# Row weights that travel with the tokens, and a combination whose normalisation is spread over three engines

## The diff under test

Before, GpSimd scattered each token row with its destination in one extra column; now a second extra column carries the row's weight, made on GpSimd by powers from the difference of the two logits (a sigmoid). When ScalarE evicts an expert's output it does so in five pieces of 128 rows, each scaled by the weights of its rows, where one scaling by a constant covered all 640 before. So the combination only adds the two rows of a token, and the weighing on ScalarE and GpSimd, the sigmoid and its mask fall away. The statistics of a half are taken in three pieces in three successive steps, beginning at steps 10, 13, 16, 19, 22 and 27. GpSimd then adds epsilon, takes the power and makes the shift from the mean, and ScalarE standardises with scale and shift in three pieces, beginning at steps 14, 17, 20, 23 and 26. The last half is finished in two pairs of tiles by VectorE, straight from the accumulators, and stored in two transfers.

```diff
+            def row_weights(b):
+
+                done = 4 * b
+                steps = ((wexp[:], const[:, 0, :], gap[:, bass.ds(b * T, T)], ALU.pow),
+                         (wrec[:], wexp[:], ones32[:, 0:T], ALU.add),
+                         (wrec[:], wrec[:], const[:, 1, :], ALU.pow),
+                         (wrec[:], wrec[:], const[:, 2, :], ALU.mult))
+                pool.wait_ge(s_sel, b + 1)
+                hold(pool, s_ppass)
+                for i, (o, x, y, op) in enumerate(steps):
+                    pl.tensor_tensor(o, x, y, op).then_inc(s_pw, 1)
+                    pool.wait_ge(s_pw, done + i + 1)
+                    hold(pool, s_ppass)
+
             def scatter(b):
                 power(B + 3 * b + 2)
+                row_weights(b)
                 pool.wait_ge(s_xf, b + 1)
                 pool.wait_ge(s_slot, b + 1)
                 hold(pool, s_ppass)
                 for k in range(2):
                     own = dstf[:, k, bass.ds(b * T, T)]
                     pl.tensor_tensor(xfw[:, :, D], own, ones32[:, 0:T], ALU.mult).then_inc(s_mark, 1)
-                    pool.wait_ge(s_mark, 2 * b + k + 1)
+                    pl.tensor_tensor(xfw[:, :, D + 1], wrec[:], (ones32[:, 0:T], wexp[:])[k], ALU.mult).then_inc(s_mark, 1)
...
@@ -925,11 +964,13 @@
             scatter(B - 2)
             for k in range(3):
                 power(B + 3 * (B - 1) + k, slice(0, TH))
+            last_weights(0)
             scatter_last(0, 0)
             for k in range(2):
                 power(B + 3 * B + k, slice(TH, T))
             scatter_last(0, 1)
             power(B + 3 * B + 2, slice(TH, T))
+            last_weights(1)
             for k in range(2):
                 scatter_last(1, k)
...
@@ -948,15 +989,11 @@
 
             cc = Chain(pool, s_pc)
 
-            def weigh(n):
+            def pair_sum(n):
                 b, hf = divmod(n, NH)
                 tiles = slice(hf * TH, (hf + 1) * TH)
-                pool.wait_ge(s_wts, 1)
                 pool.wait_ge(s_y[n], 32)
                 first, second = (y[:, tiles, :] for y in ye[b])
-                w = wts[:, 1, b * T + hf * TH:b * T + (hf + 1) * TH, None].broadcast_to([P, TH, D])
-                cc.then(pl.tensor_tensor(second, second, w, ALU.mult))
-                pool.wait_ge(s_yw, n + 1)
                 cc.then(pl.tensor_tensor(first, first, second, ALU.add))
 
             def join(n):
@@ -976,17 +1013,35 @@
                 pool.wait_ge(s_fin, n + 1)
 
             def half_power(n):
-                power(4 * B + 3 + n, slice(n % NH * TH, (n % NH + 1) * TH))
-
-            weigh(0)
+                tiles = slice(n % NH * TH, (n % NH + 1) * TH)
+                pool.wait_ge(s_mv, n + 1)
+                cc.then(pl.tensor_tensor(vare[:, tiles], mv[:, tiles, 1], epsilon[:, tiles], ALU.add))
+                pl.tensor_tensor(rstd[:, tiles], vare[:, tiles], mhalf[:, tiles], ALU.pow).then_inc(s_rstd, 1)
+                pool.wait_ge(s_rstd, 4 * B + 3 + n + 1)
+                cc.then(pl.tensor_tensor(shift[:, tiles], mv[:, tiles, 0], rstd[:, tiles], ALU.mult))
+                pl.tensor_tensor(shift[:, tiles], shift[:, tiles], minus[:, tiles], ALU.mult).then_inc(s_shift, 1)
+
+            def final_power(q, tiles):
+                pool.wait_ge(s_var, 4 * B + 3 + q + 1)
+                pl.tensor_tensor(rstd[:, tiles], vare[:, tiles], mhalf[:, tiles], ALU.pow).then_inc(s_rstd, 1)
+
+            cc.then(pl.memset(epsilon[:], LN_EPS))
+            cc.then(pl.memset(minus[:], -1.0))
+            final = NH * B - 1
+            pair_sum(0)
             join(0)
-            for n in range(NH * B - 1):
-                weigh(n + 1)
+            for n in range(final):
+                if n + 1 < final:
+                    pair_sum(n + 1)
                 half_power(n)
-                if n + 1 < NH * B - 1:
+                if n + 1 == final - 1:
+                    pair_sum(final)
+                if n + 1 < final:
                     join(n + 1)
+                else:
+                    final_power(0, slice(TH, TH + TH // 2))
                 add(n)
-            half_power(NH * B - 1)
+            final_power(1, slice(TH + TH // 2, T))
 
 
         @block.scalar
...
@@ -1188,8 +1243,10 @@
             def store_out(e, par):
                 act.wait_ge(s_edn, e + 1)
                 act.wait_ge(s_eofree, e + 1)
-                scaled(eo[:, par, :, :].rearrange("p s d -> p (s d)"), psO[:, 0:CAP],
-                       1.0 / (WSCALE * HSCALE)).then_inc(s_ec, 1)
+                act.wait_ge(s_wtof, e + 1)
+                for s in range(ST):
+                    last = scaled(eo[:, par, s, :], psO[:, s * D:(s + 1) * D], wt_of[:, par, s:s + 1])
+                last.then_inc(s_ec, 1)
 
             def expert(e, i, par, more, ahead):
                 gates(e, par, range(AHEAD, 6))
...
@@ -1216,32 +1273,28 @@
             for par in range(2):
                 expert(E - 2 + par, E // 2 - 1, par, par == 0, False)
 
-            def weigh(n):
-
+            def sum_standardise(n, tiles=range(TH)):
                 b, hf = divmod(n, NH)
-                act.wait_ge(s_wts, 1)
-                act.wait_ge(s_y[n], 32)
-                for t in range(hf * TH, (hf + 1) * TH):
-                    row = ye[b][0][:, t, :]
-                    last = nc.scalar.activation(row, row, ACT.Copy, scale=wts[:, 0, b * T + t:b * T + t + 1])
-                last.then_inc(s_yw, 1)
-
-            def choice():
-                act.wait_ge(s_sel, B + 1)
-
-                for k, sign in enumerate((-1.0, 1.0)):
-                    last = nc.scalar.activation(wts[:, k, :], gap[:], ACT.Sigmoid, scale=sign)
-                last.then_inc(s_sig, 1)
+                if tiles[0] == 0:
+                    act.wait_ge(s_shift, n + 1)
+                for t in (hf * TH + i for i in tiles):
+                    last = nc.scalar.activation(fin[b][:, t, :], ye[b][0][:, t, :], ACT.Identity, bias=shift[:, t:t + 1],
+                                                scale=rstd[:, t:t + 1])
+                if tiles[-1] == TH - 1:
+                    last.then_inc(s_std, 1)
 
             late_hooks = [{SUMS_AT: [lambda: store_out(E - 1, 1)]},
                           {STORE_AT: [lambda: store_sums(2, 0)], CS + STORE_AT: [lambda: store_sums(2, 1)]}]
-            late_hooks[0][CHOICE_AT] = [choice]
-            for n, k in enumerate(WEIGH_AT):
-                late_hooks[k // (2 * CS)].setdefault(k % (2 * CS), []).append(lambda n=n: weigh(n))
+            for n, at in enumerate(STANDARDISE_AT):
+                for i, tiles in enumerate((range(0, 2), range(2, 3), range(3, 4))):
+                    k = at + i
+                    late_hooks[k // (2 * CS)].setdefault(k % (2 * CS), []).append(
+                        lambda n=n, tiles=tiles: sum_standardise(n, tiles))
             for b in range(2, B):
                 shared(b, late_hooks[b - 2])
             store_sums(3, 0)
-            store_sums(3, 1)
+            for n in range(len(STANDARDISE_AT), NH * B - 1):
+                sum_standardise(n)
 
 
         @block.tensor
...
@@ -1450,11 +1503,14 @@
                 for i in range(begun, done):
                     t, c = divmod(i, CS)
                     o, toks = psO[:, hf * HALF + t * P:hf * HALF + (t + 1) * P], slice(t * P, (t + 1) * P)
+                    if (b, hf) == (B - 1, NH - 1) and t >= TH // 2:
+                        o = psM[:, (t - TH // 2) * P:(t - TH // 2 + 1) * P]
                     w = slice(c * D, (c + 1) * D)
                     last = split_product(o, hS[:, hf, c, 0, toks], hS[:, hf, c, 1, toks], sw_hi[:, 2, w], sw_lo[:, 2, w],
                                          c == 0, c == CS - 1)
                 if done == TH * CS:
                     last.then_inc(s_dn, 1)
+                return last
 
             def shared(b, hooks, late=None):
                 for k in range(2 * CS):
...
@@ -1554,7 +1610,8 @@
             shared(2, {DOWN_AT: [lambda: expert_down(E - 1, 1)]})
             shared(3, {}, (2, 1))
             down(3, 0, LAST_TO[-1])
-            down(3, 1)
+            down(3, 1, 0, TH * CS // 2).then_inc(s_dn, 1)
+            down(3, 1, TH * CS // 2)
 
 
         @block.vector
...
@@ -1962,6 +2017,7 @@
 
                 dve.wait_ge(s_eTc, e + 1)
                 v.tensor_tensor(xgT[:, par, 1, :], psM[:, 0:CAP], xgT[:, par, 0, :], ALU.subtract).then_inc(s_eTl, 1)
+                v.tensor_scalar(wt_of[:, par, :], xg[:, par, :, D + 1], 1.0, None, ALU.mult).then_inc(s_wtof, 1)
                 v.tensor_scalar(dst_of[:, bass.ds(e * ST, ST)], xg[:, par, :, D], 0.0, None, ALU.add).then_inc(s_dstl, 1)
 
             def expert_hidden_lo(e, par, j):
...
@@ -2014,60 +2070,75 @@
                 b, hf = divmod(n, NH)
                 return ye[b][0][:, hf * TH:(hf + 1) * TH, :]
 
-            def sum_statistics(n):
+            def sum_statistics(n, piece):
                 tiles = range(n % NH * TH, (n % NH + 1) * TH)
```

(185 more changed lines are left out.)

## What the kernel has to compute

```python
x = x + layernorm(attention(layernorm(x)))          # 8 heads, relative bias
def ffn(x):                                         # x is layernorm(x)
    logits = rmsnorm(xf) @ router_w.T
    topk_p, topk_i = top_k(softmax(logits), 2)
    rw = topk_p / sum(topk_p)
    wdense = (one_hot(topk_i) * rw[..., None]).sum(1)
    ...                                             # up to 640 tokens an expert
    gate = silu(xg @ rg); up = xg @ ru
    eout = (gate * up) @ rd
    contrib = eout * (w * valid)[..., None]
    routed = zeros_like(xf).at[dispatch].add(contrib)
    shared = silu(x @ sg) * (x @ su) @ sd
    return shared + routed
x = x + layernorm(ffn(layernorm(x)))
```

## Where the time went without the edit

| what | value |
|---|---|
| time, median of 3 runs | 944.11 us (944.09 to 944.21) |
| the profiled execution's own time | 943.78 us |
| its span in the profile | 942.1 us |
| PE busy | 848.5 us (90%) |
| DVE busy | 722.0 us (77%) |
| ACT busy | 550.4 us (58%) |
| POOL busy | 271.1 us (29%) |

### Its profile

One profiled execution on the slowest core, in us unless ns is written; L12 is line 12 of the kernel. 1 busy time (PEld: TensorE's weight loads), 2 busy tenths in 40 slices (PEclk: granted clock), 3 DMA queues, 4 the chain that ended last, 5 costly groups with the idle time before them and its releaser, 6 DMA issues.

```text
span 942.1 us, 17616 instructions
## 1 busy us (share of the span) xinstructions
PE 848.5 (90%) x6275; PEld 417.9 (44%) x6275; DVE 722.0 (77%) x1688; ACT 550.4 (58%) x802; POOL 271.1 (29%) x276
## 2 busy tenths in 40 slices
PE   3679899999999999999899999999889999998863
PEld 1133344345334434434443443444346677764433
DVE  7987787776898788689588769862587778876993
ACT  6945446645645665564565555446545677767650
POOL 7310421001412062130215133025233024444763
PEclk9789999999999999999999999999889999999997
DMA  6500640110030040012003003000201123304211
GB/s 182 159 24 2 182 135 1 31 39 1 1 90 2 2 105 11 1 32 61 3 7 93 1 1 76 16 5 13 69 6 33 50 79 115 105 29 139 77 35 34
DMA packets 52746, 48.18 MB, mean 51 GB/s; under 512 B 5577, under 2 KB 41296, under 8 KB 52666
## 3 DMA queue, kind: packets, MB, share of 16 engines
q1 hardware_dynamic: 49338, 42.39, 16.5%
q0 software_dynamic: 3328, 4.73, 1.6%
HBM read 20.72 MB, written 16.02 MB: 39 GB/s over the span
## 4 chain that ended last, share of the span: by engine, by line
PE 62%; DVE 21%; issue 7%; ACT 4%; POOL 2%; DMA 2%; SPq 1%; DVEq 0%; ACTq 0%; POOLq 0%
PE psX L1358 11%; PE psX L1309 10%; PE psS L1384 9%; PE psS L1385 8%; DVE mxh L1704 5%; PE psS L1435 3%; DVE KL L1695 3%; PE psS L1436 2%; PE psS L1437 2%; DVE probs L1918 2%; DVE bst L1570 2%; PE psS L1387 2%; PE psX L1435 2%; PE psX L1437 2%; PE psX L1436 2%
## 5 line engine op out<-in xcount | busy, mean ns | idle before, releaser
L1704 DVE TENSOR_REDUCE mxh<-psX 128x1 f32<-128x512 f32 x496 | 321.4, 686 | 92.5 <-PE psX L1312 60.0
L1045 ACT ACTIVATE probs<-psS 128x1024 f32<-128x1024 f32 x256 | 260.4, 1025 | 204.1 <-PE psS L1387 152.5
L1384 PE MATMUL psS<-Q,K 128*128 128x512 f16 x512 | 194.7, 380 | 4.5 <-issue 3.6
L1309 PE MATMUL psX<-K,Q 128*128 128x512 f16 x496 | 181.0, 386 | 14.9 <-DVE mxh L1704 7.5
L1385 PE MATMUL psS<-Q,K 128*128 128x512 f16 x512 | 194.3, 380 | 0.0
L1358 PE MATMUL psX<-probs,V 128*32 128x512 f32 x1024 | 136.4, 605 | 0.1
L1309 PEld LDWEIGHTS psX<-K,Q 128*128 128x128 f16 x496 | 46.2, 98 | 118.2 <-issue 47.5
L769 POOL TENSOR_TENSOR rstd<-vare,mhalf 128x4 f32<-128x4 f32 (+1 forms) x27 | 36.1, 1336 | 178.1 <-DVE vare L1582 165.4
L1387 PEld LDWEIGHTS psS<-devS,both_of 128*128 128x128 f16 x576 | 56.2, 98 | 68.9 <-issue 1.1
L1384 PEld LDWEIGHTS psS<-Q,K 128*128 128x128 f16 x512 | 50.3, 98 | 71.0 <-issue 21.1
L854 POOL MEMSET Q<- 1x2048 f16 x12 | 21.6, 1798 | 185.8 <-PE psX L1280 185.4
(11 more groups left out here) (254 smaller groups left out, 1619.8 us busy)
## 6 DMA issues: line engine op xcount, KB each, us to landing
xs<-in_L_attn_x_dram SPq DMA_DIRECT2D x8, 512.0 KB, 4.4
Q<-Q SPq DMA_DIRECT2D x16, 256.0 KB
K<-K SPq DMA_DIRECT2D x16, 256.0 KB
K<-KL SPq DMA_DIRECT2D x16, 256.0 KB
y_dram<-xfw SPq DMA_DIRECT2D x8, 512.0 KB, 5.6
xg_dram<-xfw SPq DMA_DIRECT2D x5, 528.0 KB, 6.0
K<-xg_dram SPq DMA_DIRECT2D x8, 330.0 KB, 3.1
Q<-in_L_ffn_rg_dram SPq DMA_DIRECT2D x8, 256.0 KB, 2.7
```

Of the source, the lines that this page charges most:

```text
L1045: nc.scalar.activation(probs[:, u % 8, :], psS[u % 2][:], ACT.Exp, scale=SCALE).then_inc(s_exp, 1)
L1309: last = mm(dst, Q1[:, hd, qt * P:(qt + 1) * P], K1[:, hd, h * HALF:(h + 1) * HALF], start=True, stop=not pieces)
L1384: mm(o, K1[:, hd, kt], Q1[:, hd, cols], start=True, stop=False)
L1704: v.tensor_reduce(mxh[:, a, g * TH + qt % TH, h:h + 1], src, AX_X, ALU.max).then_inc(free, 1)
```

## Measured

The edit cost 0.78% of the run time.

The changed kernel took 951.15 us (median of 4 runs, 948.79 to 951.63) against 944.10 us before: 7.05 us slower, a ratio of 1.0078 with a 95% interval of 1.0060 to 1.0095. The forecast was 948.5 us, slower.

What follows compares the result with a forecast made beforehand. The prediction took waits among GpSimd, ScalarE and VectorE to pace the combination, and ScalarE's split eviction to delay the experts. Terms of +5, +6 and -6 us gave +5 us; it named 948.5 us, between 938 and 956.

Steps and rivals of the forecast that it cites:

- The eviction: Expert loop: five pieces on ScalarE take about 1.6 us, not 0.70; chain 0.9 us later, some six experts pay: +5 us.
- The row weights: On GpSimd, two powers of about 1 us a batch lie beside the attention and cost nothing.
- The ring: Combination: GpSimd's residual add waits for ScalarE's last standardising piece, VectorE for GpSimd's later join; three intervals take 10 us.
- Step 27 and the tail: Combination's end: last between-step statistics begin near 918 instead of 911.8 us, +6 us; work after them gives back 6 us.
- The sum: Whole kernel: expert loop +5, later statistics in the combination +6, work after them -6, together +5 us.
- The other side: Combination: GpSimd runs ahead, VectorE's 2 us a half are all saved, time about 935 us; chance of faster 0.24.

## Afterwards

### Why the prediction was right, and where its sizes were off

The kernel lost 7.05 us. The main cause is the order of operations on GpSimd in the combination, with the split eviction of the experts' outputs second. With only the residual adds moved one half later, and the same work on every engine, the kernel took 940.24 us instead of 951.15 us; with only the eviction put back to one operation (weights not applied) it took 946.76 us, and with both 934.43 us, against 943 to 944 us before the change.

- **The eviction.** Forecast: five pieces of 128 columns take about 1.6 us instead of 0.70 us, the next Silu and all behind it come 0.9 us later, and some six experts pay 5 us. The mechanism held; the size was a little high. The five pieces took 1.40 us, an expert 12.0 instead of 11.2 us, the stage 4.6 us more. The Trainium skill, ScalarE: Activation LUTs, section What ACT_TABLE_LOAD costs, says that each pointer operand of one value a partition adds some 93 ns to an activation, and that those in a row overlap by as much. The traces come near both: a 128x128 f32 activation with a pointer as scale (the weighing of the kernel before) took 386 to 390 ns (medians), one with pointers as scale and bias (the standardising after) 478 to 482 ns; and five eviction pieces of 369 ns each took 1.40 us together, so each overlapped the next by some 0.11 us.
- **The row weights.** Forecast: made on GpSimd beside the attention, with two powers of about 1 us a batch, they cost nothing. No cost shows: a power of a whole batch (128x8) took 1.64 us, but the experts began between 744.8 and 747.6 us in the five profiles with these weights, and at 746.55 us before.
- **The ring.** Forecast: GpSimd's residual add of a half waits for ScalarE's last standardising piece, and the join of the half two later, for which VectorE waits, stands behind that add; three intervals between the statistics of successive halves take 10 us, those on either side 8 and 12 us. Measured: 7.0, then 10.3, 10.0 and 10.0, then 12.2 us. What the forecast did not name is the second way back: ScalarE's first piece waits for GpSimd's shift, 15.2 us in all from 868 to 920 us. So starting ScalarE's pieces one step earlier brought the three intervals only to 9.2 to 9.3 us, and the time, 950.64 us, can't be told from 951.15 us; taking the add out of the way shortened both ways at once (waits for the shift in the same window: 2.1 us).
- **Step 27 and the tail.** Forecast: the last statistics that run between the steps, at step 27, come 6 us later from the ring alone, and 6 us are given back in the tail behind them. Measured by the lengths of the stages: 6.4 us later, and 4.7 us given back to the last add. The mis-sized term is the tail: the last add came 17.9 us behind those statistics and not 17, and the stretch from it to the end was 0.4 us longer than before. GpSimd still stood ahead of it: from 929.6 to 938.2 us it worked through a join, two adds and its powers, idle for 1.3 us in all.
- **The sum.** +5 +6 -6 = +5 us was forecast (949.1 us by the sum, where 948.5 us was named); the stages gave +4.6 +6.4 -4.3 = +6.7 us, the medians +7.05 us. The time of 951.15 us lies 2.65 us above the forecast and inside its range.
- **The other side.** The forecast's rival, that GpSimd runs ahead and VectorE's freed time is all saved, did not come about. In the profile VectorE waited for the joins of the first five halves, 2.1 to 8.0 us each. With the adds moved and the evictions as changed the kernel came to 940.24 us, not 935 us; with the eviction in one operation as well, to 934.43 us.

VectorE's load did fall, as the change sets out: over the five intervals it was busy 41.4 of 42.4 us before and 28.3 of 49.5 us after. The time went to waits: in these intervals VectorE waits 16.2 us for GpSimd's joins and 4.5 us for ScalarE, and GpSimd, turn after turn, 3.9 to 4.5 us for ScalarE.

### What to carry to other kernels

When work is taken off a busy engine and spread over others, follow the in-order programs once round: an operation that finishes one item, put in an engine's program ahead of the operation that releases the next item, closes a ring, and the ring's length replaces the busy engine as the pace. Moving such a finishing operation one item later added no work and was worth 10 us here, while moving its supplier earlier took nothing measurable off the time, as the supplier itself waited on the same turn. And five pieces of one eviction took twice its time; look at what stands behind it in program order before calling it hidden.

### What the runs showed of the hardware

The two sigmoid activations before came with two table loads of 1.28 us each, in the middle of ScalarE's steps; with the weights made by powers on GpSimd and the standardising done as Identity there is no table load in this stage any more. No gain from that can be seen: VectorE then stood idle 8.0 us ahead of the first sum, for whose rows GpSimd had to wait until 868.9 us (864.5 us before).

VectorE's subtraction of two tiles in SBUF took 0.69 us by itself and 1.64 us where it ran against GpSimd's sums (start 892.87 us, while GpSimd's add and pair sum ran from 892.69 to 895.64 us):

```profile
891.41 0.69 DVE L1973 TENSOR_TENSOR probs<-V,probs 128x512 f16<-128x512 f32 x1
...
892.87 1.64 DVE L1973 TENSOR_TENSOR probs<-V,probs 128x512 f16<-128x512 f32 x1
```

And GpSimd's pair sum, 1.27 us elsewhere, took 1.60 us in the same stretch, while its add there kept 1.28 us. The two engines slow each other where such operations meet, as these timings read; what exactly they share was not tried.
